# A two-layer graph network on one core: the start of the program in another order, and the edge norms split in two groups of four

## The chip, the core and the metric

The kernel runs on one core of a Trainium2 chip. The metric is the device time in microseconds (us) of one execution. The engines of a core work through their own lists of instructions, each strictly as written, and wait for each other by semaphores: TensorE (PE in the profile), VectorE (DVE), ScalarE (ACT), GpSimd (POOL) and SyncE (SP, which here only issues transfers). ScalarE and GpSimd issue transfers too.

## What is computed

There are 100,000 nodes with 128 features, 25,000 edges sorted by destination, and two layers, each added to its input after a layer norm and a relu. The reference, cut to what matters:

```python
h = maximum(layernorm(x), 0)                       # layer 0
m = relu(concat(h[src], h[dst], edge_attr) @ msg_W1 + msg_b1) @ msg_W2 + msg_b2
agg = segment_sum(m, dst)
u = relu(concat(h, agg) @ upd_W1 + upd_b1) @ upd_W2 + upd_b2
x = x + layernorm(h + u) * gamma + beta
h = maximum(layernorm(x), 0)                       # layer 1
m = relu(concat(h[src], edge_attr) @ W1a + b1a) @ W1b + b1b
agg = segment_sum(m, dst) / maximum(segment_count(dst), 1)
x = x + relu(concat(h, agg, u0) @ W2a + b2a) @ W2b + b2b
```

Only the rows that are a destination of some edge have an aggregate other than zero. So the kernel treats all nodes first as if they had none, and computes the rows with edges again beside them.

## The kernel before

**Tiling.** Nodes come in 98 *pairs* of 1024 rows (8 tiles of 128), edges in 49 *groups* of 512 (4 tiles). A first phase runs all pairs through both layers and, beside them, all edge groups through layer 0. A second phase runs the edge groups through layer 1 and scatters their rows over the output. The change touches the first phase alone, but for the loads of `W1as` and `W1bs`, which the second phase needs.

**Steps.** The first phase is one loop `for s in range(FIRST, END)`, from step -4 to step 102, written out once for each engine. In step `s` an engine does the parts of several pairs, and the order of the `if` blocks in its loop body is the order of its work. An edge group `k` takes an even step `2k` and the odd one behind it; so two steps, an even and an odd one, make a *period*. There is no planner: all order is written by hand.

**One step.** ScalarE normalizes and relus pair `s+1` into `n_xn` (`norm(..., X, ...)`, eight activations, semaphore `xn`). TensorE transposes it into PSUM `psT` (`hT_ps`); ScalarE copies it out with a relu (`hT`); TensorE multiplies with `upd_W1s` into `psU` (`u_ps`); ScalarE relus it into `n_uT` (`uT`); TensorE multiplies with `upd_W2s` into `psD` (`d_ps`). VectorE adds `n_xn`, to which GpSimd has added the bias row (`hb`), into `n_t` (`t`), takes statistics, and from them gets the scales and shifts of the step's norms (`variances`, a root on ScalarE into `an.sd`, `invert`); one such *batch* of 36 columns serves the norms of pairs and edges together. Then comes the affine part (L699, L707), GpSimd starts a transfer that adds `x`, and the pair's second norm follows (`X1`, semaphore `x1n`), transposed into `psT` (`h1T_ps`), copied (`h1T`), multiplied with `W2as` into `psV` and `psU` (`v1_ps`, `v0_ps`), relued, and multiplied with `W2bs` into `psD`.

**The edges in an even step.** ScalarE normalizes the gathered source rows (`XS` into `a_xsn`, four activations, `xsn`) and destination rows (`XD` into `a_xdn`, four, `xdn`), all at L531 as one row of eight in the trace. TensorE transposes both into the two halves of `psU` (`sd_ps`); these *edge transposes* wait for `xsn`, for `xdn`, and for `uT`, since `psU` still holds `u_ps` until ScalarE has read it. ScalarE then copies them into `a_sdT` (`sdT`), and its next work is the eight activations of the next pair's norm, which stand at the head of the following step.

**The start.** SyncE loads the edges' column lists (`dstc`, `srcc`, `nextc`), two pairs of `x`, and the row lists. GpSimd gathers edge rows as soon as the column lists are there. From the lists VectorE makes the run lengths and counts per destination in three pieces, `lists_first`, `lists_second`, `lists_third`, with small products on TensorE between them (`fold_first`, `fold_second`); the last piece splits a folded bias into bfloat16 parts, which SyncE moves to `msg_upd_rows`, and takes the reciprocal of the counts (L760), which only the second phase reads. `bias_split` does the like with another bias row.

## Time and profile before

| | us |
|---|---|
| median of 3 runs | 2338.21 |
| lowest, highest | 2336.64, 2338.73 |
| the profiled execution: its own time | 2340.09 |
| the profiled execution: span of the trace | 2338.3 |

| engine | busy, us | share of the span |
|---|---|---|
| TensorE, matmul | 2209.0 | 94% |
| VectorE | 1950.4 | 83% |
| GpSimd | 1877.9 | 80% |
| ScalarE | 1607.0 | 69% |

The busy share is a mean over stages. The chain of waits is the better view: followed back from the last instruction it says at each moment what the end was waiting for. "issue" in it is time for which the profile names no releaser; such a gap can still be a wait for a semaphore, and then the instruction that ended just ahead of it on another engine shows which.

### The profile page before, as it was taken

Reading aid. Unit: us, or ns where it says so; the run is one execution under the profiler, and the core shown is the slowest. Engines: PE = TensorE matmul, PEld = TensorE weight load, DVE = VectorE, ACT = ScalarE, POOL = GpSimd, SP = SyncE. Lnnn points to the kernel's source line nnn. Section 1 sums busy time; section 2 is a strip of 40 time slices with the busy share of each in tenths; the row PEclk is TensorE's granted clock in tenths of the full one; section 3 lists DMA queues with packets and bytes.
Section 4 is the critical chain, followed back from the end, with each engine's and each line's share of the span. In section 5 each row is a group of like instructions: output and inputs, shape, how many; then the busy total and the mean of one; then the engine's idle time right before and its main releaser. Section 6 shows DMA issues by size and latency. Waiting matters only on the chain.

```text
span 2338.3 us, 38040 instructions
## 1 busy us (share of the span) xinstructions
PE 2209.0 (94%) x11138; PEld 1446.2 (62%) x11138; DVE 1950.4 (83%) x7314; ACT 1607.0 (69%) x3092; POOL 1877.9 (80%) x1527
## 2 busy tenths in 40 slices
PE   3899999999999999999999999999968999999997
PEld 2566666666666666666666666666644555555554
DVE  7899999999999999999999999999847677677663
ACT  3688888888888888888888888888833433334332
POOL 5788888888888888888888888888627888888876
PEclk8999999999999999999999999999989999999999
DMA  5546555564655556465555646555444444444441
GB/s 147 142 135 175 165 157 159 163 182 142 175 164 157 159 164 183 140 175 163 157 159 163 183 139 176 163 158 150 126 132 125 140 132 132 134 140 132 133 132 55
DMA packets 185564, 351.16 MB, mean 150 GB/s; under 512 B 37833, under 2 KB 90839, under 8 KB 185358
## 3 DMA queue, kind: packets, MB, share of 16 engines
q1 hardware_dynamic: 131150, 245.61, 31.2%
q0 software_dynamic: 51744, 101.48, 19.9%
q8 instruction: 90, 1.47, 0.3%
q10 hardware_dynamic: 2464, 1.64, 0.2%
q14 instruction: 116, 0.95, 0.2%
HBM read 220.91 MB, written 129.25 MB: 150 GB/s over the span
## 4 chain that ended last, share of the span: by engine, by line
PE 81%; POOL 9%; issue 5%; DVE 2%; ACT 1%; DMA 1%; POOLq 0%; SPq 0%; ACTq 0%; DVEq 0%
PE psD L353 17%; PE psU L331 16%; PE psV L331 16%; PE psT L326 8%; PE psD L344 8%; POOL out L931 4%; POOL room L927 4%; PE psD L331 3%; PE psD L350 3%; PE psU L326 2%; PE psV L451 2%; PE psU L344 2%; PE psV L452 2%; PE psV L344 2%; PE psV L450 1%
## 5 line engine op out<-in xcount | busy, mean ns | idle before, releaser
L531 ACT ACTIVATE room<-room,an_shift,an_rstd 128x128 f32<-128x128 f32 x1568 | 623.1, 483 | 10.1 <-DVE an_shift L691 7.0
L672 DVE BATCH_NORM_STATS2 an_stats<-room 128x6 f32<-128x128 f32 x2352 | 481.4, 277 | 9.3 <-DMA room<-x 5.9
L353 PE MATMUL psD<-W2bs,room 128*128 128x128 f32 x3136 | 402.1, 281 | 0.0
L353 PEld LDWEIGHTS psD<-W2bs,room 128*128 128x128 f32 x3136 | 364.8, 191 | 44.4 <-issue 44.4
L931 POOL DMA_INDIRECT row_map_scratch<-edge_row,rowidx x196 | 294.2, 1501 | 59.7 <-issue 59.7
L326 PEld LDWEIGHTS psT<-ident,room 128*128 128x128 f32 x1960 | 230.4, 142 | 172.0 <-issue 163.4
L927 POOL DMA_INDIRECT src_row<-row_map_scratch,srcc x196 | 286.4, 1461 | 59.7 <-issue 59.7
L326 PE MATMUL psT<-ident,room 128*128 128x128 f32 x1960 | 256.3, 274 | 45.7 <-ACT room L531 25.1
L941 POOL TENSOR_TENSOR room<-room,free_b 128x1024 f32<-128x1024 f32 x98 | 232.2, 2369 | 38.1 <-DVE room L707 23.0
L521 ACT ACTIVATE room<-psT 128x1024 f32<-128x1024 f32 (+1 forms) x294 | 251.3, 873 | 11.2 <-PE psT L326 11.2
L927 POOL DMA_INDIRECT room<-x_scratch,src_row x196 | 197.0, 1005 | 75.8 <-issue 57.0
L931 POOL DMA_INDIRECT out<-room,rowidx x196 | 205.1, 1046 | 61.8 <-issue 52.6
L927 POOL DMA_INDIRECT a_room<-x,dstc x196 | 193.0, 985 | 61.7 <-issue 55.4
L927 POOL DMA_INDIRECT a_room<-x,srcc x196 | 193.2, 986 | 59.3 <-issue 59.2
L835 DVE TENSOR_TENSOR room<-room,psD 128x1024 f32<-128x1024 f32 x98 | 119.6, 1221 | 120.7 <-PE psD L344 120.7
L699 DVE SCALAR_TENSOR_TENSOR room<-room,an_mean,free_b 128x128 f32<-128x128 f32 x784 | 215.9, 346 | 1.7
L707 DVE SCALAR_TENSOR_TENSOR room<-room,an_rstd,free_b 128x128 f32<-128x128 f32 x784 | 213.7, 343 | 0.0
L522 ACT ACTIVATE room<-psV,cols 128x512 f32<-128x512 f32 x98 | 62.0, 684 | 214.6 <-PE psV L331 214.6
L344 PEld LDWEIGHTS psD<-upd_W2s,room 128*128 128x128 f32 x1568 | 189.9, 195 | 26.3 <-issue 23.5
L331 PE MATMUL psU<-room,upd_W1s 128*128 128x512 f32 x392 | 188.4, 604 | 13.9 <-ACT room L521 13.9
L344 PE MATMUL psD<-upd_W2s,room 128*128 128x128 f32 x1568 | 194.2, 278 | 1.2 <-ACT room L522 1.2
L331 PE MATMUL psV<-room,W2as 128*128 128x512 f32 x392 | 185.2, 595 | 3.1 <-ACT room L521 2.2
(118 smaller groups left out, 3943.9 us busy)
## 6 DMA issues: line engine op xcount, KB each, us to landing
room<-x SPq DMA_DIRECT2D x98, 512.0 KB
room<-x POOLq DMA_DIRECT2D x98, 512.0 KB, 6.3
x_scratch<-room SPq DMA_DIRECT2D x98, 512.0 KB, 3.4
out<-room SPq DMA_DIRECT2D x98, 512.0 KB, 4.2
a_room<-edge_attr_T SPq DMA_DIRECT2D x49, 256.0 KB, 3.5
a_same<-same_scratch SPq DMA_DIRECT2D x49, 256.0 KB, 3.2
x_scratch<-a_room SPq DMA_DIRECT2D x49, 256.0 KB, 4.6
room<-x_scratch SPq DMA_DIRECT2D x49, 256.0 KB, 3.0
```

Source lines behind the costliest of these rows:

```text
L326: last = pe.transpose(tile(ps, j), tile(src, j), ident[:, :])
L331: last = pe.matmul(ps, weights[:, row, h * P:(h + 1) * P], part, start=(k == 0), stop=(k == len(parts) - 1))
L344: last = pe.matmul(tile(ps, j), tile(part, j), weights[:, h, :], start=(h == 0), stop=(h == len(parts) - 1))
L353: last = pe.matmul(tile(ps, j), tile(part, j), weights[:, h, :], start=False, stop=(h == len(parts) - 1 and j == first + TILES - 1))
L521: return act.activation(out_, in_, ACT.Relu)
L531: last = act.activation(tile(dst, j), tile(src, j), func, bias=an.shift[r][:, c:c + 1], scale=an.rstd[r][:, c:c + 1])
L672: last = dve.bn_stats(norms.stats[b % 2][:, first + j, :], tile(src, j))
L699: last = dve.scalar_tensor_tensor(out=tile(t, j), in0=tile(t, j), scalar=an.mean[r][:, c:c + 1], in1=gamma_b, op0=ALU.subtract, op1=ALU.mult)
L707: last = dve.scalar_tensor_tensor(out=tile(dst, j), in0=tile(t, j), scalar=an.rstd[r][:, c:c + 1], in1=beta_b, op0=ALU.mult, op1=ALU.add)
L927: pool.indirect_dma_start(out=dst, out_offset=None, in_=table, in_offset=bass.IndirectOffsetOnAxis(ap=idx, axis=0)).then_inc(semaphore, 16)
L931: pool.indirect_dma_start(out=table, in_=src, in_offset=None, out_offset=bass.IndirectOffsetOnAxis(ap=idx, axis=0), bounds_check=n_nodes - ...
L941: return pool.tensor_tensor(tiles(t), tiles(t), row.unsqueeze(1).broadcast_to([P, n, P]), ALU.add)
```

## The change

- SyncE loads the first pair of `x` ahead of the lists; the second pair comes behind the row lists.
- ScalarE computes a root of a constant (`first_root`) among its first loads, which brings the table of the root function in then. The loads of `W1as` and `W1bs` move behind step -1.
- VectorE: `lists_first` stands behind the first `invert`; `lists_third` moves from the end of step -1 to the end of step 0, `bias_split` from the end of step 0 to the end of step 1; the reciprocal of the counts moves to the end of step 96, in a room of its own. SyncE's transfers of these move along.
- TensorE: `fold_first` stands behind the first `upd_W1s` product.
- GpSimd adds the bias row to the first pair in step -1, ahead of the gathers of that step.
- In every even step: ScalarE's four `XS` norms stand behind the root, ahead of `hT`; its four `XD` norms stand behind `uT`. TensorE's edge transposes stand behind the `upd_W2s` product instead of ahead of it.

The core of the diff:

```diff
+            load_x(0)
             sp.dma_start(dstc[:, :, :], dst_cols).then_inc(lists_in, 16)
             sp.dma_start(srcc[:, :, :], src_cols).then_inc(lists_in, 16)
-            load_x(0)
             sp.dma_start(nextc[:, :, :], next_cols).then_inc(next_in, 16)
-            load_x(1)
             sp.dma_start(dstr, dst_rows).then_inc(rows_in, 16)
             sp.dma_start(prevr, prev_rows).then_inc(rows_in, 16)
+            load_x(1)
...
# tensor: the block ahead of the upd_W2s product goes, and stands behind it
                     rows_product(psD, [n_uT[p % 2]], upd_W2s, 0, PAIR_TILES).then_inc(N["d_ps"], 1)
+                e = k
+                if even and edge(e):
+                    pe.wait_ge(A["xsn"], e + 1)
+                    if pair(s + 1):
+                        pe.wait_ge(N["uT"], s + 1 + 1)
+                    if pair(s - 3):
+                        pe.wait_ge(N["v0T"], s - 3 + 1)
+                    transposes(psU[:, 0:GROUP], a_xsn, TILES)
+                    pe.wait_ge(A["xdn"], e + 1)
+                    transposes(psU[:, GROUP:PAIR], a_xdn[e % 2], TILES).then_inc(A["sd_ps"], 1)
...
# scalar: at the start, then in the loop (root(s) is the former sqrt block)
+            act.wait_ge(const_ready, 1)
+            act.activation(first_root[:, :], eps[:, :], ACT.Sqrt, bias=eps[:, :], scale=1.0 / D)
...
+                if 0 <= s <= LAST_BATCH:
+                    root(s)
                 e = k
+                if even and edge(e):
+                    act.wait_ge(S["norms"], 2 * e - 1 + 3)
+                    if edge(e - 1):
+                        act.wait_ge(A["sd_ps"], e - 1 + 1)
+                    norm(2 * e - 1, XS, TILES, a_xsn, a_xs[e % 2]).then_inc(A["xsn"], 1)
...
                     relu(n_uT[p % 2][:, :], psU[:, :], col(UPD_B1)).then_inc(N["uT"], 1)
+                e = k
+                if even and edge(e):
+                    if edge(e - 2):
+                        act.wait_ge(A["t"], e - 2 + 1)
+                    norm(2 * e - 1, XD, TILES, a_xdn[e % 2], a_xd[e % 4]).then_inc(A["xdn"], 1)
...
# vector
-                if s == -2:
-                    lists_first()
...
                     invert(an, s % 2, S["link"], s + 3).then_inc(S["norms"], 1)
+                if s == -2:
+                    lists_first()
+                    dve.wait_ge(n_x_in[1], landed(1, 4))
+                    last = stats(an, s + 1, X, PAIR_TILES, n_x[1])
...
-                if s == -1:
+                if s == 0:
                     lists_third()
-                if s == 0:
+                if s == 1:
                     bias_split()
+                if s == NP - 2:
+                    dve.wait_ge(L["rcount"], 1)
+                    dve.reciprocal(rcount, rcount).then_inc(L["rcount"], 1)
...
# gpsimd
-                p = s
+                p = s if s > 0 else 0 if s == -1 else -1
```

The order on ScalarE in an even step of the steady part. Before (`room17` takes `hT`, `room12` the second norm, `a_room14` `XS`, `a_room6` `XD`, `room19` `uT`, `room20` `h1T`, `room26` `sdT`, `room8` the next pair's norm):

```order
L574 ACTIVATE an_sd0<-an_sumsq0,eps 128x36
L521 ACTIVATE room17<-psT 128x1024
L531 ACTIVATE room12<-room6,an_shift0,an_rstd0 128x128 x8
L531 ACTIVATE a_room14<-a_room0,an_shift1,an_rstd1 128x128 x4
L531 ACTIVATE a_room6<-a_room4,an_shift1,an_rstd1 128x128 x4
L522 ACTIVATE room19<-psU,cols 128x1024
L521 ACTIVATE room20<-psT 128x1024
L521 ACTIVATE room26<-psU 128x1024
L531 ACTIVATE room8<-room2,an_shift0,an_rstd0 128x128 x8
L522 ACTIVATE room24<-psV,b2a_full 128x1024
```

And now:

```order
L555 ACTIVATE an_sd0<-an_sumsq0,eps 128x36
L534 ACTIVATE a_room14<-a_room0,an_shift1,an_rstd1 128x128 x4
L524 ACTIVATE room17<-psT 128x1024
L534 ACTIVATE room12<-room6,an_shift0,an_rstd0 128x128 x8
L525 ACTIVATE room19<-psU,cols 128x1024
L534 ACTIVATE a_room6<-a_room4,an_shift1,an_rstd1 128x128 x4
L524 ACTIVATE room20<-psT 128x1024
L524 ACTIVATE room26<-psU 128x1024
L534 ACTIVATE room8<-room2,an_shift0,an_rstd0 128x128 x8
L525 ACTIVATE room24<-psV,b2a_full 128x1024
```

`XS` has moved ahead of `hT` and the second norm, `XD` from ahead of `uT` to behind it. Behind `sdT` the next pair's norm still comes at once.

The order on TensorE in the same step, from `u_ps` (`room17` with `upd_W1s`) to the next step's `hT_ps` (`room8`). Before:

```order
L331 MATMUL psU<-room17,upd_W1s 128x512 x2
L326 MATMUL psT<-ident,room12 128x128 x8
L326 MATMUL psU<-ident,a_room14 128x128 x4
L326 MATMUL psU<-ident,a_room6 128x128 x4
L344 MATMUL psD<-upd_W2s,room19 128x128 x8
L331 MATMUL psV<-room20,W2as 128x512 x2
L331 MATMUL psU<-room20,W2as 128x512 x2
L326 MATMUL psT<-ident,room8 128x128 x8
```

And now:

```order
L332 MATMUL psU<-room17,upd_W1s 128x512 x2
L327 MATMUL psT<-ident,room12 128x128 x8
L345 MATMUL psD<-upd_W2s,room19 128x128 x8
L327 MATMUL psU<-ident,a_room14 128x128 x4
L327 MATMUL psU<-ident,a_room6 128x128 x4
L332 MATMUL psV<-room20,W2as 128x512 x2
L332 MATMUL psU<-room20,W2as 128x512 x2
L327 MATMUL psT<-ident,room8 128x128 x8
```

The two rows of edge transposes (from `a_room14` and `a_room6`) and the product with `upd_W2s` have changed places; between the edge transposes and the next pair's transposes there are now two rows of products instead of three.

The order on VectorE at the start, around the addition that makes the first `t` (the row that writes from `psD`). Before, it stood behind all of `lists_third`, of which the rows ahead of it here are the last:

```order
L748 CAST msg_upd_parts<-msg_upd_f 1x128
L755 CAST counts_hi<-room23 49x512
L757 TENSOR_TENSOR counts_lo<-room23,counts_hi 49x512
L758 TENSOR_SCALAR room25<-room23 49x512
L760 RECIPROCAL room25<-room25 49x512
L835 TENSOR_TENSOR room10<-room8,psD 128x1024
```

Now it stands ahead of it, and these are the rows from it to the first three of `lists_third`:

```order
L845 TENSOR_TENSOR room10<-room8,psD 128x1024
L684 BN_STATS an_stats0<-room10 128x6 x8
L690 TENSOR_TENSOR an_diff0<-an_stats0 128x36
L691 TENSOR_TENSOR an_both0<-an_stats0 128x36
L693 SCALAR_TENSOR_TENSOR an_sq0<-an_diff0 128x36
L695 SCALAR_TENSOR_TENSOR an_mean0<-an_diff0,an_stats0 128x36
L698 TENSOR_TENSOR an_sumsq0<-an_sq0,an_both0 128x36
L684 BN_STATS an_stats1<-room3 128x6 x8
L701 RECIPROCAL an_rstd0<-an_sd0 128x36
L703 SCALAR_TENSOR_TENSOR an_shift0<-an_mean0,an_rstd0 128x36
L752 COPY msg_upd_W<-psV 128x128
L753 COPY msg_upd_f<-psV 1x128
```

The reciprocal over 49x512 no longer stands there at all; the affine part of the first pair follows behind `lists_third`.

## Rows read from the trace of the kernel before

**Rows 1.** The page: chain that ended last, share of the span by engine.

```profile
PE 81%; POOL 9%; issue 5%; DVE 2%; ACT 1%; DMA 1%; POOLq 0%; SPq 0%; ACTq 0%; DVEq 0%
```

**Rows 2.** Windows by stage: the steady stretch of phase one.

```profile
200.00:1600.00 1400.00, 1369.15 (x7522) 939.38 (x7522) 1295.46 (x5009) 1163.24 (x2261) 1191.17 (x903) 1.00 0.57 163
```

**Rows 3.** Groups by line, TensorE, 200 to 1600 us: the edge transposes (last: idle before).

```profile
L326 PE MATMUL psU<-ident,a_room 128*128 128x128 f32 x328 | 43.6, 276 | 30.9 <-issue 30.9
```

**Rows 4.** Chain of waits, 1000 to 1042 us: start, us, what; an even step.

```profile
1002.30 1.72 PE psU L331 x4
...
1004.89 0.78 issue
...
1006.74 1.79 PE psD L344 x16
1008.53 1.72 PE psV L331 x4
1010.25 1.72 PE psU L331 x4
1011.96 0.87 PE psT L326 x8
```

**Rows 5.** Timeline, 1000 to 1042 us: start, us, engine, line, tiles [idle before <- releaser].

```profile
1001.40 3.18 ACT L531 ACTIVATE a_room<-a_room,an_shift,an_rstd 128x128 f32<-128x128 f32 x8
...
1004.48 1.10 ACT L522 ACTIVATE room<-psU,cols 128x1024 f32<-128x1024 f32 x1
...
1005.68 1.06 PE L326 MATMUL psU<-ident,a_room 128*128 128x128 f32 x8 [0.78 <-issue]
...
1006.78 1.02 ACT L521 ACTIVATE room<-psU 128x1024 f32<-128x1024 f32 x1 [0.29 <-PE psU L326]
...
1007.70 3.17 ACT L531 ACTIVATE room<-room,an_shift,an_rstd 128x128 f32<-128x128 f32 x8
...
1021.77 1.12 ACT L522 ACTIVATE room<-psU,cols 128x1024 f32<-128x1024 f32 x1 [1.65 <-PE psU L331]
```

**Rows 6.** Timeline, 0 to 75 us: gathers, lists, first steps.

```profile
4.10 1.10 POOL L927 DMA_INDIRECT a_room<-x,dstc  x1 [2.62 <-DMA srcc<-src_cols]
...
17.39 1.65 DVE L672 BATCH_NORM_STATS2 an_stats<-a_room 128x6 f32<-128x128 f32 x8 [1.08 <-DMA a_room<-x,srcc]
...
22.51 0.29 DVE L730 COPY msg_W2T<-psV 128x128 f32<-128x128 f32 x1 [2.74 <-PE psV L363]
...
27.80 2.05 PE L344 MATMUL psD<-upd_W2s,room 128*128 128x128 f32 x16 [1.20 <-ACT room L522]
...
30.42 0.29 DVE L740 COPY msg_upd_W<-psV 128x128 f32<-128x128 f32 x1 [4.15 <-PE psV L375]
...
34.42 3.35 DVE L760 RECIPROCAL room<-room 49x512 f32<-49x512 f32 x1
...
37.69 1.15 DVE L835 TENSOR_TENSOR room<-room,psD 128x1024 f32<-128x1024 f32 x1
...
43.23 0.41 DVE L766 CAST bias_parts<-bias_rest 1x512 bf16<-1x512 f32 x1
...
45.09 2.17 DVE L699 SCALAR_TENSOR_TENSOR room<-room,an_mean,free_b 128x128 f32<-128x128 f32 x8
```

**Rows 7.** Timeline, 57 to 110 us: up to where TensorE is full.

```profile
57.88 2.22 DVE L699 SCALAR_TENSOR_TENSOR room<-room,an_mean,free_b 128x128 f32<-128x128 f32 x8
...
84.25 3.62 PE L344 MATMUL psD<-upd_W2s,room 128*128 128x128 f32 x16
...
91.55 1.04 PE L326 MATMUL psT<-ident,room 128*128 128x128 f32 x8
```

**Rows 8.** DMA issues, 0 to 60 us: size, median us from issue to landing.

```profile
dstc<-dst_cols SPq DMA_DIRECT2D x1, 98.0 KB, 2.4
...
nextc<-next_cols SPq DMA_DIRECT2D x1, 98.0 KB, 5.7
```

**Rows 9.** Timeline, 1676 to 1746 us: VectorE in step 97.

```profile
1690.32 1.22 DVE L835 TENSOR_TENSOR room<-room,psD 128x1024 f32<-128x1024 f32 x1 [2.86 <-PE psD L344]
```

More of the change, by code:

```diff
@@ L124, in build @@
         o_half = 2 * room.index(n_out[0])
-        samer, count, through, count2, ones_r, zeros_r, count3, rcount = (
-            half[k][0:EG, :] for k in (v_half, v_half + 1, v_half + 2, v_half + 3,
-                                       v_half + 4, v_half + 5, v_half + 6, v_half + 7))
+        samer, count, through, count2, ones_r, zeros_r = (half[v_half + k][0:EG, :] for k in range(6))
+        rcount = row_room("_rcount")
         dstr, prevr = (row_room(k, I32) for k in ("_dst", "_prev"))
@@ L434, in _ @@
                 e = k
-                if even and edge(e):
-                    pe.wait_ge(A["xsn"], e + 1)
-                    if pair(s + 1):
-                        pe.wait_ge(N["uT"], s + 1 + 1)
-                    if pair(s - 3):
-                        pe.wait_ge(N["v0T"], s - 3 + 1)
-                    transposes(psU[:, 0:GROUP], a_xsn, TILES)
-                    pe.wait_ge(A["xdn"], e + 1)
-                    transposes(psU[:, GROUP:PAIR], a_xdn[e % 2], TILES).then_inc(A["sd_ps"], 1)
                 if not even and edge(e):
@@ L595, in _ @@
                     norm(p + 2, X1, PAIR_TILES, n_x1n[p % 2], n_x1[p % 4]).then_inc(N["x1n"], 1)
-                e = k
-                if even and edge(e):
-                    act.wait_ge(S["norms"], 2 * e - 1 + 3)
-                    if edge(e - 1):
-                        act.wait_ge(A["sd_ps"], e - 1 + 1)
-                    norm(2 * e - 1, XS, TILES, a_xsn, a_xs[e % 2]).then_inc(A["xsn"], 1)
-                    if edge(e - 2):
-                        act.wait_ge(A["t"], e - 2 + 1)
-                    norm(2 * e - 1, XD, TILES, a_xdn[e % 2], a_xd[e % 4]).then_inc(A["xdn"], 1)
                 p = s + 1
@@ L850, in _ @@
                 p = s + 3
-                if pair(p):
+                if pair(p) and p != 1:
                     dve.wait_ge(n_x_in[p % 4], landed(p, 4))
```

58 lines of the change are left out of this document (31 added, 27 removed).

## The prediction

> **What bounds the kernel now.** I read the chain of waits first: 81% of the span stands on TensorE and 5% on "issue" [rows 1]. Then the windows: between 200 and 1600 us TensorE is busy 1369 of 1400 us at a granted clock of 1.00, which is its 2.4 GHz level [rows 2]. So in the long middle of phase one only idle time of TensorE can be won or lost. Third, the groups by line for that stretch: of the groups only one has idle time ahead of it, the edge transposes, 30.9 us over 328 matmuls, eight for each of 41 periods: 0.75 us a period [rows 3]. The profile calls it "issue", but the timeline shows what it is: `uT` on ScalarE runs from 1004.48 to 1005.58, and the transposes into `psU`, which must wait for it, begin at 1005.68 [rows 5]. `uT` itself had its input at 1004.02, the end of `u_ps` (1002.30 + 1.72) [rows 4]; it was late because ScalarE was still in the eight edge norms begun at 1001.40 [rows 5]. Last I read the timeline of the start, where TensorE waits mostly for VectorE's list work [rows 6, 7].
>
> **The steady part, step by step.** I count from T, the end of `u_ps` in an even step, to the end of the next step's `hT_ps`. Before: 1012.83 (1011.96 + 0.87) less 1004.02 is 8.81 us, the wait of 0.78 in it [rows 4].
>
> Now. With `XS` (half of 3.18 us) ahead of it, the second norm ends 1.6 us later than the 1001.5 or so at which it made way for the edge norms, at about 1003.1; that is ahead of T, and `XD` is behind `uT`. So `uT` starts 0.04 us after T (the gap from 1006.74 to 1006.78 [rows 5]), takes 1.10, and TensorE follows 0.10 later: T + 1.24. The wait is now ahead of `d_ps`, which needs `uT` just as the transposes do; it shrinks from 0.78 to 0.37 us (1.24 less the 0.87 of `h1T_ps`). That is the gain, 0.41 us a period.
>
> Then the other side. `d_ps` takes 1.79 us behind other work [rows 4] and took 2.05 behind a wait [rows 6]: T + 3.29. The edge transposes, with no wait of their own now (`XD` ends near T + 2.7), take 0.87 as the eight of `hT_ps` do: T + 4.16. ScalarE starts `sdT` 0.04 later, and from its start to the end of the next pair's norm were 4.09 us (1006.78 to 1007.70 + 3.17 [rows 5]): T + 8.29. TensorE meanwhile has only `v1` and `v0`, 2 times 1.72, and is through at T + 7.60. Before, `d_ps` lay there too, and the norm, done at 1010.87, came 1.09 us before `hT_ps` wanted it (1011.96). That cover is gone: TensorE now waits until T + 8.39, some 0.8 us, and `hT_ps` takes 1.06 behind a wait (as the edge transposes did [rows 5]): T + 9.45. That is 0.64 us longer than 8.81.
>
> Bounds for what restarts cost: if neither block is slower behind a wait, the end is T + 9.00, 0.19 us longer; if `hT_ps` alone is, T + 9.19, 0.38 longer. The trace has a row for each of the two behind a wait, the `d_ps` one from the start of the program, so I go near them and take 0.60.
>
> The odd step has no edge norms, and its order is unchanged, so it does not give this back. The even steps from 4 to 94 count: 46 times 0.60 is 27.6 us lost. GpSimd's addition to the edge rows waits for `sd_ps`, which comes about 1.4 us later than before after T; GpSimd is busy 1191 of 1400 us plus the issue gaps [rows 2]. If that made its node addition late, `t` and the second norm would follow; the second norm has 0.9 us to spare before T, so I cost it at nothing, at most at a few tenths a period.
>
> **The start.** (1) The column lists landed 2.4 us after issue with nothing ahead; `nextc`, issued behind the first `x`, took 5.7 [rows 8]. Now `dstc` and `srcc` stand behind it too, so GpSimd's first gather moves from 4.10 to about 7, and VectorE's first edge statistics, which waited for the gathers, from 17.39 to about 20.4 [rows 6]. That takes away what the earlier first norm and the early table load would bring: they leave VectorE and ScalarE waiting here. (2) From 17.39 to 26.27 (30.42 less its idle 4.15) VectorE did edge statistics, `lists_second`, the third pair; 2.74 of it waited for `fold_first` [rows 6], which is now long done. So 20.4 + 6.1 = 26.5 is where the first `t` can start, against 37.69: 11.2 us earlier. (3) Much of it is paid back. `lists_third` without the reciprocal (30.42 to 34.42, 4.0 us) now lies ahead of the first affine part: 26.5 + 5.5 (37.69 to 43.23) + 4.0 = 36.0 against 45.09. `bias_split` (43.23 to 45.09, 1.86) lies ahead of the second: 57.88 becomes about 50.7 [rows 6, 7], 7.2 us earlier. (4) At the last wait of the start, `d_ps` at 84.25 took 3.62 us, against 2.05, at a lower clock, and stood behind all sixteen norms and `uT`; with `XS` out of the way and a fuller TensorE I take 2.8 us more. So the `hT_ps` at 91.55 [rows 7] comes 10 us earlier. Bounds: 7, if (4) brings nothing; 13, if the gathers are not late.
>
> **The rest.** The reciprocal, 3.35 us [rows 6], moves into step 96. VectorE idles 2.86 us ahead of the next `t` there [rows 9], but the `out` additions in between release `psD` for the last `d_ps`; between 0 and 3.35, I take 1. The loads of `W1as` and `W1bs` and SyncE's list stores move behind other issues; their readers come steps or a phase later, so nothing. GpSimd's first bias addition goes ahead of gathers whose statistics lie behind the first affine part: nothing.
>
> Sum: -10 + 27.6 + 1 = +18.6 us on 2340.1 for the profiled execution, 1.9 above the median of the runs. On the median, 2338.2 + 18.6 = 2356.8: 2357 us.
>
> **Rivals.**
> - *ScalarE keeps up and only the gain is left.* Then 46 times 0.41 and the start are won: 2338.2 - 18.9 - 10 + 1 = 2310. For it: one wait is visibly shortened, and ScalarE is busy only 1163 of 1400 us [rows 2]. Against it: the norm must end within the 3.44 us of `v1` and `v0` behind the edge transposes, and the rows give 4.23 with both hand-overs. It decides at 3.44. 12%.
> - *Restarts are free.* 46 times 0.19 is 8.7, so 2338.2 - 10 + 8.7 + 1 = 2338. For it: both waits are under 1 us. Against it: the edge transposes took 1.06 behind a wait in every period, not 0.87 (43.6 us over 41 [rows 3]). 13%. The Trainium skill ("TensorE: Matmul & The Clock Gate", "Architectural detail: the array is 16× 32×32, not 1× 128×128") says that TensorE's queue can pull weight loads ahead of matmuls in flight; taken alone that would give this rival's 2338. The trace does not agree: it shows 1.06, since what is loaded is itself what the wait is for.
> - *The start brings little* because the late lists cost more than 3 us or GpSimd falls behind with its gathers: gain 2 instead of 10, 2365. 8%.
> - *The clock falls.* If each of the two waits left the next block at the lower level, as `d_ps` at 84.25 shows (3.62 against 2.05), that were 3.1 us a period, about 2500. Against it: the granted clock stays at 1.00 through 41 waits of 0.75 us, and the new ones are of that size. 4%. The Trainium skill (the same page, "A second HAM failure mode: psum-queue depth-cycling") tells of a kernel whose short idles between groups of matmuls made the clock swing between its levels; by that rule this rival would hold, and the trace so far shows no swing.
>
> **How the numbers follow.** The forecast has 63%; its own range, with 0.38 to 0.64 a period, 7 to 13 at the start and 0 to 3.35 at the end, is 2343 to 2364. With the restarts rival below and the start's rival above I give 2333 to 2368 for 8 in 10; out of it are the first and the last rival and tails. A measurement of this kernel tells changes above about 0.2%, 4.7 us. Slower by more: 63 + 8 + 4 = 75%. The free restarts split: 9% within, 4% faster. Faster in all 12 + 4 = 16%.
>
> **What would show it.** In the groups by line, 200 to 1600 us: about 0.37 us a period of idle ahead of `upd_W2s` products, none ahead of the edge transposes, and some 0.8 a period ahead of `psT` transposes, released by ScalarE's norm. The first `t` on VectorE near 26.5 and the fifth pair's `hT_ps` near 81.5; GpSimd's first gather near 7. The end of phase one is then some 18 us later. No idle time ahead of `psT` in the middle would make the forecast wrong at its main step.

## The result, and the profile after

The changed kernel took 2368.93 us (median of 4 runs, 2366.35 to 2370.97), the kernel before 2337.43 beside it (2336.21 to 2338.73): a ratio of 1.0134, with a 95% interval of 1.0119 to 1.015. It is 31.5 us slower where 18.6 were forecast, and lies 0.9 us above the upper end of the range given for 8 in 10, 2368 (4.9 above the forecast's own bounds). The profiled execution has a span of 2364.5 us and a time of its own of 2366.35; that of before had 2338.3 and 2340.09.

Where it went, by places that both traces have: the end of the fifth pair's `hT_ps` came 12.55 us earlier (80.04 against 92.59, [rows 7]); each of the 46 periods from there on is 0.86 us longer (34.95 against 34.09 on the mean), together 39.5; what comes behind them lost 2.05 more. So phase one, which ends with the last addition into `out`, ended at 1767.27 instead of 1738.27, 29.0 us later. Phase two took 597.2 us in this profiled execution and 600.0 in that of before, and between 593.9 and 599.3 in those of ten experiments. The change does not touch it; the traces account for the 29.0, and the other 2.5 of the medians' 31.5 lie within this spread.

The groups by line of the changed kernel on TensorE, 200 to 1600 us (busy us, mean ns | idle before, and what ended it), against [rows 3]:

```profile
L327 PE MATMUL psT<-ident,room 128*128 128x128 f32 x1280 | 168.1, 274 | 30.0 <-ACT room L534 30.0
L345 PE MATMUL psD<-upd_W2s,room 128*128 128x128 f32 x1280 | 160.0, 278 | 13.3 <-ACT room L525 13.3
L332 PE MATMUL psV<-room,msg_W1s 128*128 128x512 f32 x160 | 78.2, 611 | 0.1
...
L327 PE MATMUL psU<-ident,a_room 128*128 128x128 f32 x320 | 41.5, 273 | 0.0
```

The idle time ahead of the edge transposes is gone. Two take its place, over 40 periods each: 0.33 us ahead of the product with `upd_W2s`, ended by `uT`, and 0.75 ahead of the next pair's transposes, ended by its norm. These are the two waits of the prediction, in their places and close to their sizes (0.37 and 0.8).

The timeline of one period of the changed kernel on TensorE (start, us, ..., [idle before <- releaser]), against [rows 4]; the last row is the next period's edge transposes, 34.95 us later:

```profile
1015.42 2.05 PE L345 MATMUL psD<-upd_W2s,room 128*128 128x128 f32 x16 [0.33 <-ACT room L525]
1017.31 1.04 PE L327 MATMUL psU<-ident,a_room 128*128 128x128 f32 x8
...
1022.53 1.09 PE L327 MATMUL psT<-ident,room 128*128 128x128 f32 x8 [0.75 <-ACT room L534]
1023.62 1.96 PE L332 MATMUL psV<-room,msg_W1s 128*128 128x512 f32 x4
...
1052.26 1.04 PE L327 MATMUL psU<-ident,a_room 128*128 128x128 f32 x8
```

And ScalarE's in the same stretch, against [rows 5]:

```profile
1014.25 1.11 ACT L525 ACTIVATE room<-psU,cols 128x1024 f32<-128x1024 f32 x1 [1.24 <-PE psU L332]
1015.26 1.64 ACT L534 ACTIVATE a_room<-a_room,an_shift,an_rstd 128x128 f32<-128x128 f32 x4
...
1018.38 1.02 ACT L524 ACTIVATE room<-psU 128x1024 f32<-128x1024 f32 x1 [0.57 <-PE psU L327]
1019.30 3.18 ACT L534 ACTIVATE room<-room,an_shift,an_rstd 128x128 f32<-128x128 f32 x8
1022.38 1.10 ACT L525 ACTIVATE room<-psV,b2a_full 128x1024 f32<-128x1024 f32 x1
```

`sdT` begins at 1018.38 and the norm behind it ends at 1022.48, 4.10 us later; the transposes follow 0.05 later. One row further stands what the prediction did not follow: `v1T`, queued behind the norm, ends at 1023.48, only 0.14 us ahead of the end of `hT_ps` (1023.62), and the message product of the odd step writes into the `psV` that `v1T` reads. The chain of waits of the changed kernel has that product one period on, with the transposes ahead of it:

```profile
1057.48 1.09 PE psT L327 x8
1058.57 2.81 PE psV L332 x6
```

Before, the same six matmuls took 2.58 us:

```profile
1012.84 2.58 PE psV L331 x6
```

TensorE's weight loads (PEld) show where the 0.23 are. Before, the first load of that product follows the last one of the transposes (which ends at 1012.60) without a gap; in the changed kernel it begins 0.21 us behind it, and 0.12 behind the end of `v1T`. Before:

```profile
1012.57 0.30 PEld L331 LDWEIGHTS psV<-room,msg_W1s 128*128 128x128 f32 x2
```

And now:

```profile
1022.53 0.86 PEld L327 LDWEIGHTS psT<-ident,room 128*128 128x128 f32 x8 [1.58 <-ACT room L534]
1023.60 0.30 PEld L332 LDWEIGHTS psV<-room,msg_W1s 128*128 128x128 f32 x2 [0.21 <-issue]
```

So a period is accounted for: idle time 0.33 and 0.75 instead of 0.75; the `upd_W2s` product 2.05 instead of 1.79, the next pair's transposes 1.09 instead of 0.87, the message product 2.81 instead of 2.58, and the edge transposes 0.89 in the chain instead of 1.06. That is 0.33 + 0.26 + 0.22 + 0.23 - 0.17 = 0.87. More than half of the loss is busy time: blocks that run slower because they start behind a wait.

The clock played no part. The window by stage of the changed kernel, 200 to 1600 us, still has it at 1.00, the 2.4 GHz level, and 43.3 us of idle TensorE, which is the 30.0 and 13.3 above (columns, as in [rows 2]: the stretch, its length, the busy us of PE, PEld, DVE, ACT and POOL, each with its number of instructions, the granted clock, the DMA share, GB/s):

```profile
200.00:1600.00 1400.00, 1356.66 (x7326) 914.89 (x7325) 1265.55 (x4890) 1128.52 (x2204) 1158.79 (x883) 1.00 0.55 159
```

The page's chain by engine, against [rows 1], tells another story:

```profile
PE 63%; POOL 16%; ACT 9%; issue 8%; DVE 3%; DMA 1%; POOLq 0%; ACTq 0%; SPq 0%; DVEq 0%
```

TensorE lost 18 points, 8 of them to ScalarE and 7 to GpSimd: the chain runs from the late norm back to VectorE's `t`, to GpSimd's addition (L956) and to its gathers. If that were the cause, GpSimd would be the bound of the changed kernel. Experiment 6 below is about this.

The start of the changed kernel on the timeline, GpSimd's first gather, VectorE's edge statistics, first `t` and first two affine parts, against [rows 6, 7]:

```profile
6.05 1.10 POOL L942 DMA_INDIRECT a_room<-x,dstc  x1 [4.57 <-DMA srcc<-src_cols]
...
18.87 1.65 DVE L684 BATCH_NORM_STATS2 an_stats<-a_room 128x6 f32<-128x128 f32 x8 [4.74 <-DMA a_room<-x,srcc]
...
24.30 1.21 DVE L845 TENSOR_TENSOR room<-room,psD 128x1024 f32<-128x1024 f32 x1
...
33.71 2.16 DVE L711 SCALAR_TENSOR_TENSOR room<-room,an_mean,free_b 128x128 f32<-128x128 f32 x8
...
47.98 2.17 DVE L711 SCALAR_TENSOR_TENSOR room<-room,an_mean,free_b 128x128 f32<-128x128 f32 x8
```

The forecasts were 7, 20.4, 26.5, 36.0 and 50.7: all some 1 to 3 us too late. At the end of phase one, against [rows 9], the reciprocal and the product that then waits:

```profile
1707.61 3.33 DVE L886 RECIPROCAL row_rcount<-row_rcount 49x512 f32<-49x512 f32 x1
...
1716.39 2.02 PE L345 MATMUL psD<-upd_W2s,room 128*128 128x128 f32 x16 [2.35 <-DVE room L829]
```

### The profile page after: what moved, and what is told of

Read it like the earlier page. It is cut to its first block, busy times and chain, and to the rows that moved or that the text cites. A ratio compares the mean times of both kernels' runs of the same rounds, so it can differ in the third digit from the quotient of the medians.

```text
span 2364.5 us, 38039 instructions
## 1 busy us (share of the span) xinstructions
PE 2235.6 (95%) x11138; PEld 1445.7 (61%) x11138; DVE 1945.7 (82%) x7314; ACT 1599.7 (68%) x3093; POOL 1886.7 (80%) x1527
## 4 chain that ended last, share of the span: by engine, by line
PE 63%; POOL 16%; ACT 9%; issue 8%; DVE 3%; DMA 1%; POOLq 0%; ACTq 0%; SPq 0%; DVEq 0%
PE psD L354 14%; PE psV L332 11%; PE psU L332 11%; PE psD L345 7%; ACT room L534 6%; PE psT L327 6%; POOL out L946 4%; POOL room L942 4%; POOL src_row L942 3%; PE psD L332 3%; ACT room L525 3%; PE psD L351 2%; PE psV L444 2%; POOL a_room L942 2%; PE psU L345 2%
## 5 line engine op out<-in xcount | busy, mean ns | idle before, releaser
L942 POOL DMA_INDIRECT src_row<-row_map_scratch,srcc x196 | 300.8, 1535 | 59.7 <-issue 59.7
L946 POOL DMA_INDIRECT row_map_scratch<-edge_row,rowidx x196 | 281.1, 1434 | 59.7 <-issue 59.7
L942 POOL DMA_INDIRECT a_room<-x,dstc x196 | 198.0, 1010 | 63.6 <-issue 58.4
L956 POOL TENSOR_TENSOR room<-room,free_b 128x1024 f32<-128x1024 f32 x98 | 232.6, 2373 | 19.2 <-DVE room L719 11.4
L345 PE MATMUL psD<-upd_W2s,room 128*128 128x128 f32 x1568 | 199.3, 281 | 19.0 <-ACT room L525 16.7
L719 DVE SCALAR_TENSOR_TENSOR room<-room,an_rstd,free_b 128x128 f32<-128x128 f32 x784 | 213.6, 342 | 0.0
L525 ACT ACTIVATE room<-psU,cols 128x1024 f32<-128x1024 f32 x98 | 109.1, 1113 | 146.0 <-PE psU L332 146.0
```

The lines of the kernel that those rows point to most:

```text
L345: last = pe.matmul(tile(ps, j), tile(part, j), weights[:, h, :], start=(h == 0), stop=(h == len(parts) - 1))
L525: return act.activation(out_, in_, ACT.Relu, bias=bias)
L942: pool.indirect_dma_start(out=dst, out_offset=None, in_=table, in_offset=bass.IndirectOffsetOnAxis(ap=idx, axis=0)).then_inc(semaphore, 16)
L946: pool.indirect_dma_start(out=table, in_=src, in_offset=None, out_offset=bass.IndirectOffsetOnAxis(ap=idx, axis=0), bounds_check=n_nodes - ...
L956: return pool.tensor_tensor(tiles(t), tiles(t), row.unsqueeze(1).broadcast_to([P, n, P]), ALU.add)
```

## The experiments

Theory N, the prediction's: the edge reordering costs its two waits in every even step, the start gains. Theory G, the chain's: GpSimd, shifted by the later `sd_ps`, has become the bound. Of the twelve runs, 1 and 2 part the change in two, 3 and 4 part the edge reordering, 5 takes the newly seen term away, 6 tests theory G, 7 and 8 look for a better order, 9 to 12 take up what was still unproved of the end, the start and that better order.

**1. The start alone.** The changed kernel with the eight edge norms in one block ahead of `uT` and the edge transposes ahead of the `upd_W2s` product, as before.

```diff
                     norm(p + 2, X1, PAIR_TILES, n_x1n[p % 2], n_x1[p % 4]).then_inc(N["x1n"], 1)
+                e = k
+                if even and edge(e):
...
+                    norm(2 * e - 1, XS, TILES, a_xsn, a_xs[e % 2]).then_inc(A["xsn"], 1)
...
+                    norm(2 * e - 1, XD, TILES, a_xdn[e % 2], a_xd[e % 4]).then_inc(A["xdn"], 1)
...
                     transposes(psT, n_x1n[p % 2], PAIR_TILES).then_inc(N["h1T_ps"], 1)
+                e = k
+                if even and edge(e):
...
+                    transposes(psU[:, 0:GROUP], a_xsn, TILES)
+                    pe.wait_ge(A["xdn"], e + 1)
+                    transposes(psU[:, GROUP:PAIR], a_xdn[e % 2], TILES).then_inc(A["sd_ps"], 1)
```

> The changed kernel with the edge norms and the edge transposes back in their old order; only the start and the reciprocal are moved. Period means the two steps of one edge group. Theory N (the loss is the next pair's norm, late behind sdT, and what follows from it): period back to 34.08 us, all of the start kept: 2337.4 - 12.6 + about 2 for the reciprocal in step 96 = about 2327. Theory G (GpSimd's node addition is late, and the start's new order is what shifted it): period stays near 34.95, about 2368.

Measured: 2331.83 us against 2337.15, ratio 0.9973 (0.9963 to 0.9984), about 5 above the 2327 expected. The period is back at 34.09, and the old wait with it. From the second edge group on, its edge transposes come 7.6 to 8.1 us earlier than before; the end of phase one is 6.9 earlier (1731.35), the last 1 us lost at the reciprocal (a wait of 0.72 behind L827 in its trace). So the start by itself is worth about 8 us and not 12.55: the other 4.4 at the fifth pair are there only when the edge reordering is there too. In this kernel the product with `upd_W2s` of that place still took 3.55 us at the lower clock, as in [rows 7]; in the changed kernel it took 2.05.

**2. The edge reordering alone.** The kernel before, with only the splitting of the edge norms and the exchange on TensorE.

```diff
                     act.activation(an.sd[s % 2][:, :], an.sumsq[s % 2][:, :], ACT.Sqrt, bias=eps[:, :], scale=1.0 / D
                                    ).then_inc(S["sd"], 1)
+                e = k
+                if even and edge(e):
...
+                    norm(2 * e - 1, XS, TILES, a_xsn, a_xs[e % 2]).then_inc(A["xsn"], 1)
...
                     relu(n_uT[p % 2][:, :], psU[:, :], col(UPD_B1)).then_inc(N["uT"], 1)
+                e = k
+                if even and edge(e):
...
+                    norm(2 * e - 1, XD, TILES, a_xdn[e % 2], a_xd[e % 4]).then_inc(A["xdn"], 1)
```

> The kernel before with only the edge norms split in two groups of four and the edge transposes behind the upd_W2s product. Theory N: period 34.95, so 2337.4 + 47 x 0.87 = 2378, less 2 to 4 us at the last wait of the start: about 2375. Theory G, if the start is what shifted GpSimd: period near 34.08 or below, 2320 to 2340.

Measured: 2374.83 us, ratio 1.0162 (1.0145 to 1.0179), period 34.95. TensorE's waits, 200 to 1600 us (total, times, longest), are those of the changed kernel, 30.0 and 13.3:

```profile
PE psT L326 <- ACT room L532: 30.0, 40, 0.8
PE psD L344 <- ACT room L523: 13.3, 40, 0.3
```

So the whole loss is in the edge reordering, whatever the start does. The time came out as expected, but not all of its parts: at the fifth pair's `hT_ps`, which ends at 92.32 instead of 92.59, the reordering alone gains 0.3 us and not 2 to 4.

**3. The exchange on TensorE alone.** The changed kernel with the edge norms in one block ahead of `uT` (ScalarE's part of 1), the edge transposes still behind the product: of the diff of 1, the rows with `norm` alone.

```diff
+                    norm(2 * e - 1, XS, TILES, a_xsn, a_xs[e % 2]).then_inc(A["xsn"], 1)
...
+                    norm(2 * e - 1, XD, TILES, a_xdn[e % 2], a_xd[e % 4]).then_inc(A["xdn"], 1)
```

> The changed kernel with ScalarE's eight edge norms in one block ahead of uT again; TensorE keeps the edge transposes behind the upd_W2s product. Theory N: counted from T (end of u_ps), uT wait 0.78 ahead of d_ps, d_ps 2.05, transposes 0.87 to T + 4.57, sdT and norm to T + 8.70, hT_ps done at T + 9.84, and the 0.28 in the odd step stays: period about 35.4, 2337 - 12 + 47 x 1.3 = about 2387. Theory G: the edge norms do not touch GpSimd's addition, so the period stays at 34.95 or falls.

Measured: 2400.31 us, ratio 1.0268 (1.0248 to 1.0289), period 35.5 to 35.7. TensorE's waits:

```profile
PE psD L345 <- ACT room L525: 37.5, 39, 1.1
PE psT L327 <- ACT room L534: 29.3, 39, 0.8
```

`uT` is late by the whole block of norms again, the product waits for it, and the wait behind the norm stays. The direction is as expected, the time was 13 us higher: the period is 0.1 to 0.3 us longer than the 35.4 expected, and a first period of 40.67 was not foreseen.

**4. ScalarE's split alone.** The changed kernel with the edge transposes ahead of the product: of the diff of 1, the rows with `transposes` alone.

```diff
+                    transposes(psU[:, 0:GROUP], a_xsn, TILES)
...
+                    transposes(psU[:, GROUP:PAIR], a_xdn[e % 2], TILES).then_inc(A["sd_ps"], 1)
```

> The changed kernel with TensorE's edge transposes ahead of the upd_W2s product again; ScalarE keeps the two groups of four, XD behind uT. Theory N: the transposes start at T + 1.24, wait for XD to T + 2.7, end near T + 3.2; d_ps, v1, v0 to T + 8.45; sdT and the norm end at T + 7.8, ahead of that, so no wait of hT_ps and no extra in the odd step: period about 34.6, total about 2352. Theory G: d_ps and with it t come later than in the changed kernel, so the norm that waits for t is later: period 34.95 or more.

Measured: 2358.76 us, ratio 1.0091 (1.007 to 1.0111), period 34.79. TensorE's waits:

```profile
PE psU L327 <- ACT a_room L533: 34.4, 40, 0.9
PE psU L327 <- issue: 15.1, 40, 0.4
```

Now the transposes of `XS` wait for `uT` (0.38) and those of `XD` for their norm (0.86), and nothing waits ahead of `psT`: with the product between them and `hT_ps`, the norm keeps its cover. Both halves of the reordering lose, in different places; the period was 0.2 above the expected 34.6.

**5. The message product released earlier.** The changed kernel, but in odd steps `v1T` is written in two halves, and the message product, which needs `psV`'s first half free, waits for the first only.

```diff
-                        pe.wait_ge(N["v1T"], s - 3 + 1)
+                        pe.wait_ge(S["v1lo"], (s - 1) // 2)
...
-                    relu(n_v1T[p % 2][:, :], psV[:, :], b2a_full[:, 1:2]).then_inc(N["v1T"], 1)
+                    if even:
+                        relu(n_v1T[p % 2][:, :], psV[:, :], b2a_full[:, 1:2]).then_inc(N["v1T"], 1)
+                    else:
+                        relu(n_v1T[p % 2][:, 0:GROUP], psV_lo, b2a_full[:, 1:2]).then_inc(S["v1lo"], 1)
+                        relu(n_v1T[p % 2][:, GROUP:PAIR], psV_hi, b2a_full[:, 1:2]).then_inc(N["v1T"], 1)
```

> The changed kernel with v1T of the odd steps in two activations of 512 columns; the message product waits for the first only (it overwrites only that half of psV). Claim: 0.28 us a period is lost because v1T follows the late norm and ends just when TensorE is through with hT_ps, so that the weights of the message product cannot be loaded ahead and its block takes 2.81 instead of 2.58. If so: block 2.58, period 34.70, about 11 us under the changed kernel, 2357. If the 0.23 has another cause: period 34.95, 2368 or a little more.

Measured: 2357.80 us, ratio 1.0087 (1.0071 to 1.0104), 11.1 below the changed kernel; period 34.71. The chain of waits has the product at its old length, behind transposes that still come late:

```profile
1017.77 1.09 PE psT L327 x8
1018.86 2.58 PE psV L332 x6
```

and the weight loads follow one another without the gap:

```profile
1017.76 0.86 PEld L327 LDWEIGHTS psT<-ident,room 128*128 128x128 f32 x8 [1.58 <-ACT room L534]
1018.59 0.30 PEld L332 LDWEIGHTS psV<-room,msg_W1s 128*128 128x128 f32 x2
```

That is the term the prediction lacked, shown by itself: 0.24 us a period, 11 us in all.

**6. GpSimd unburdened.** The changed kernel with GpSimd's row-map transfers (eight a period in most of phase one) put behind its loop. Only its periods count: the whole took 2842.51 us.

```diff
-                g = s - SET_SLOT
-                if edge(g):
...
-                    for j in range(TILES):
-                        scatter(row_map, rowidx[:, g, j:j + 1], edge_row[:, g, j:j + 1], map_set[g % 4])
...
+            for g in range(EG):
+                for j in range(TILES):
+                    scatter(row_map, rowidx[:, g, j:j + 1], edge_row[:, g, j:j + 1], map_set[g % 4])
...
```

> The changed kernel with the eight row map transfers of each period taken out of GpSimd's loop and run behind it (some 500 us longer in all; only the period counts). Theory N: GpSimd's addition comes much earlier, yet the period stays at 34.95, with 0.75 of wait ahead of hT_ps. Theory G (the chain of waits names GpSimd's addition, then t, ahead of the norm): the norm starts earlier and the period falls, to 34.4 or less.

Measured: period 34.94 to 34.95, unchanged. TensorE's waits, and VectorE's for `t`:

```profile
PE psT L327 <- ACT room L534: 30.0, 40, 0.8
PE psD L345 <- ACT room L525: 13.2, 40, 0.3
```

```profile
DVE room L845 <- PE psD L345: 74.9, 40, 1.9
```

VectorE no longer waits for GpSimd, and the loss is all there. Theory G falls. The chain had put the start of ScalarE's late norm down to VectorE's `t`, which ended just ahead of it; but the norm stands behind `sdT` in ScalarE's own list, and that sets it.

**7. The XS norms a step earlier.** Experiment 1's kernel, with the four `XS` norms of an edge group in the odd step before, ahead of that step's `uT`; the four `XD` norms stay ahead of `uT` in the even step.

```diff
-                if even and edge(e):
+                e = k + 1 if s % 2 else 0
+                if s == 0 or s > 0 and not even and edge(e):
...
                     norm(2 * e - 1, XS, TILES, a_xsn, a_xs[e % 2]).then_inc(A["xsn"], 1)
+                e = k
+                if even and edge(e):
...
                     norm(2 * e - 1, XD, TILES, a_xdn[e % 2], a_xd[e % 4]).then_inc(A["xdn"], 1)
```

> The kernel of the first run (edge transposes ahead of the upd_W2s product) with the four XS norms moved into the odd step ahead, between the second norm and uT, where ScalarE idles 1.65 us; XD stays ahead of uT. Theory N: uT starts 0.04 behind its input, the wait shrinks from 0.75 to 0.37, and sdT and the next norm keep the cover of d_ps: period 33.7, 47 x 0.40 = 19 us under the first run, about 2312. If any shortening of the uT wait is given back behind sdT: 34.08 or more, 2331.

Measured: 2314.17 us, ratio 0.9898 (0.9881 to 0.9914): faster than both kernels. The period is 33.71 for the greater part, and 34.25 to 34.36 in three stretches of the first 750 us. In the first of them (211 to 348 us) VectorE waits up to 2.2 us for GpSimd's addition, and GpSimd for nothing but the 0.30 us gaps of its issues.

**8. And a product between.** That kernel, with `u_ps` of the next pair between the two halves of the `W2bs` product in even steps, so that ScalarE gets `uT`'s input earlier against the edge transposes.

```diff
                     for half_ in range(2):
+                        if half_ and between:
+                            first_product(s + 1)
                         biased_rows_product(psD, [n_v0T[p % 2], n_v1T[p % 2]], W2bs, TILES * half_).then_inc(N["o_ps"], 1)
                 p = s + 1
-                if pair(p):
...
-                    pair_product(psU, upd_W1s, 0, 0, n_hT[p % 2]).then_inc(N["u_ps"], 1)
+                if pair(p) and not between:
+                    first_product(p)
```

> The same, and in even steps TensorE does u_ps between the two halves of the W2bs product, so that uT is ready long before it is wanted. Theory N: no wait of TensorE is left in the steady part, period 34.08 - 0.95 = 33.15, 47 x 0.95 = 45 us under the first run, about 2287. If GpSimd is then the bound (it waits for almost nothing already): period between 33.15 and 34.08.

Measured: 2311.33 us, ratio 0.9887 (0.987 to 0.9903): the lowest median here, but not clear of experiment 7's. Of the two cases expected it is the second. The period is 33.15 in early stretches and mostly 34.07 to 34.1 in the second half. There VectorE waits for GpSimd, whose own list shows none but the 0.30 us gaps of its issues: its pace is the bound. VectorE's waits, 200 to 1600 us:

```profile
DVE room L852 <- POOL room L963: 69.7, 57, 2.2
```

**9. The reciprocal in pieces.** The changed kernel with the reciprocal cut in eight, one piece in each of steps 10 to 17.

```diff
-                if s == NP - 2:
+                if 10 <= s < 18:
...
-                    dve.reciprocal(rcount, rcount).then_inc(L["rcount"], 1)
+                    part = slice((s - 10) * 64, (s - 9) * 64)
+                    dve.reciprocal(rcount[:, part], rcount[:, part]).then_inc(L["rcount"], 1)
```

> The changed kernel, with the reciprocal of the counts cut into eight pieces of 49x64, one in each of the steps 10 to 17, instead of one of 49x512 in step 96. If the reciprocal is what makes the last period of phase one 36.94 us instead of 34.95, the last period is 34.95, nothing changes in the pieces' own periods (VectorE has idle time there), and the time is 2.0 us lower, about 2367. If that last period is long for another reason (the ramp-down of the loop, the out additions that GpSimd no longer delays), it stays at 36.9 and the time at 2369.

Measured: 2375.58 us, ratio 1.0174 (1.0158 to 1.0189), 6.6 slower than the changed kernel. The last period is 34.95, as expected: the reciprocal was the late loss. But the four periods of steps 10 to 17 took 38.55, 36.37, 38.65 and 36.1, together 9.9 us more, for eight pieces of 0.54. The expectation that VectorE's idle time hides them was wrong. GpSimd's timeline in the first of these periods, and VectorE's:

```profile
263.17 5.65 POOL L947 DMA_INDIRECT row_map_scratch<-edge_row,rowidx  x1 [0.30 <-issue]
...
282.79 4.11 POOL L947 DMA_INDIRECT row_map_scratch<-edge_row,rowidx  x1 [0.30 <-issue]
```

```profile
261.05 0.54 DVE L887 RECIPROCAL row_rcount<-row_rcount 49x64 f32<-49x64 f32 x1
...
263.52 2.17 DVE L719 SCALAR_TENSOR_TENSOR room<-room,an_rstd,free_b 128x128 f32<-128x128 f32 x8
...
275.17 1.22 DVE L845 TENSOR_TENSOR room<-room,psD 128x1024 f32<-128x1024 f32 x1 [3.33 <-POOL room L957]
```

GpSimd issues most transfers in about 1 us; here two of one period took 5.65 and 4.11, where the changed kernel at this place has one of 4.3. GpSimd waited for next to nothing in that stretch, VectorE waited 3.33 for its addition, and TensorE 1.54 for VectorE's `out` addition. The pieces seem to have shifted VectorE's affine rows against GpSimd's issues; no run isolates that.

In the two longer of the four periods the clock took part too. At the end of the first, TensorE idled 0.76 us, did one block of transposes (246.98 to 248.07) and idled 1.54; then the granted clock was 0.50, the 1.2 GHz level, and the `upd_W2s` product took 3.46 us. At the end of the third it was the same (0.75 and 1.54 us idle, 3.42 for the product). At the end of the second and of the fourth a wait of 1.54 and of 1.23 stood alone, and the product took 2.02 both times. The product of the first and of the second, and the window of the first (columns as in [rows 2]):

```profile
249.61 3.46 PE L345 MATMUL psD<-upd_W2s,room 128*128 128x128 f32 x16 [1.54 <-DVE room L829]
...
287.37 2.02 PE L345 MATMUL psD<-upd_W2s,room 128*128 128x128 f32 x16 [1.54 <-DVE room L829]
```

```profile
250.00:252.80 2.80, 2.80 (x15) 2.80 (x14) 2.57 (x14) 0.37 (x1) 2.48 (x3) 0.50 0.02 0
```

That is 1.4 us more for the product, twice; how much of the 9.9 it makes, beside GpSimd's issues, is not separated.

**10. The column lists first.** The changed kernel with `dstc` and `srcc` loaded ahead of the first pair of `x`, as before.

```diff
-            load_x(0)
             sp.dma_start(dstc[:, :, :], dst_cols).then_inc(lists_in, 16)
             sp.dma_start(srcc[:, :, :], src_cols).then_inc(lists_in, 16)
+            load_x(0)
```

> The changed kernel with the two column lists loaded ahead of the first pair of x, as before; all else as changed. If the late lists cost the start what the prediction says, GpSimd's first gather comes near 4 us instead of 6.05, the first edge statistics near 17 instead of 18.87, the first t up to 2 us earlier, and the fifth pair's transposes up to 2 us earlier than 80.04: 2367 to 2369. If the first x load sets the start after all, the gathers come earlier, but the first norm later (8.17 to about 11), and the fifth pair's transposes come no earlier or later than 80.04: 2369 or above.

Measured: 2369.38 us, ratio 1.0142 (1.0127 to 1.0158), no change against 1.0134. The timeline has the gathers and statistics 2 us earlier, and the rest no better:

```profile
4.15 1.10 POOL L942 DMA_INDIRECT a_room<-x,dstc  x1 [2.68 <-DMA srcc<-src_cols]
...
16.86 1.62 DVE L684 BATCH_NORM_STATS2 an_stats<-a_room 128x6 f32<-128x128 f32 x8
...
24.76 1.22 DVE L845 TENSOR_TENSOR room<-room,psD 128x1024 f32<-128x1024 f32 x1
```

The first `t` is 0.46 us later, and the fifth pair's `hT_ps` starts at 80.04 instead of 78.94. So loaded first, `x` is worth at least as much to the start as the lists. The edit moves both at once; what the late lists cost by themselves is not shown.

**11. Experiment 8 with GpSimd unburdened** as in 6 (the same diff as there; only its periods count, 2759.1 us in all).

> The kernel with the first upd_W1s product between the two halves of the W2bs product in even steps, and with GpSimd's row-map transfers put behind its loop (so only its periods count; the whole gets some 475 us longer at the end of phase one). If GpSimd's own pace of 34.1 us is what took the gain from the middle of that kernel, the period is now 33.15 throughout, the waits ahead of the edge transposes are gone all along, and VectorE's additions no longer wait for GpSimd. If the second norm is late for another reason (ScalarE's or VectorE's order), the period goes back to 34.1 after the first few, as without this edit.

Measured: period 33.14 or 33.15 from the third on to the end, and no wait on TensorE at all between 200 and 1600 us. The window from 700 to 1600 us (columns as in [rows 2]):

```profile
700.00:1600.00 900.00, 900.00 (x4979) 619.08 (x4978) 854.48 (x3313) 770.96 (x1494) 462.39 (x382) 1.00 0.57 165
```

TensorE is busy 900 of 900 us. So it was GpSimd's pace that took 0.94 us from most periods of experiment 8's second half.

**12. Both late edits on experiment 8.** The reciprocal in pieces (9) and the lists first (10), by the diffs shown there.

> The edge norms of the odd step ahead of the first relu, the first upd_W1s product between the halves of the W2bs product in even steps, the reciprocal in eight pieces, and the column lists ahead of the first x. Sum on the 2311.3 of the same kernel without the last two edits: 0.7 to 2.0 us less for the reciprocal (its row in the kernel with the old edge order waited 0.72, in the changed one 2.35), and -2 to +2 for the lists. So 2307 to 2313 against 2337 before, a ratio of about 0.988.

Measured: 2323.18 us, ratio 0.995 (0.9936 to 0.9963): 12 us slower than experiment 8, and a miss. The four periods with the pieces took 36.76 and three times 37.3 where experiment 8 had 135.1 us for the four: 13.5 us, the price of the pieces once more, here with the clock at 1.00 in all four and GpSimd again waiting for nothing but its issue gaps. The reciprocal's share held: from the last edge transposes to the end of phase one it took 50.8 us instead of 52.5. That of the lists cannot be told apart.

## Why the prediction was wrong, point by point

The direction and the main mechanism, the two new waits, held; one step failed, and it put the result outside the range.

- **The failed step: "The odd step has no edge norms, and its order is unchanged, so it does not give this back."** It was used as if the odd step could not lose either, and the term, 0.60 us a period, stops at the end of its `hT_ps`. The order is unchanged, but ScalarE arrives late: `v1T` stands behind the norm that sets `hT_ps`. The odd step lost 0.23 to 0.24 us more (2.81 against 2.58; experiment 5), so the term was 0.86 instead of 0.60 (0.62 from the even step, 0.24 from the odd one), and 46 times the difference is 12 us. The upper bound, 0.64, was one of the counted segment alone.
- **From T to the end of `hT_ps`.** Forecast 9.45 against 8.81. Measured 1023.62 less T, 1014.23 (the end of `u_ps`, 1012.50 + 1.73 in its chain), that is 9.39. Right, and so were the pieces: `uT` 0.02 behind T, a wait of 0.33, the product 2.05, the norm through 4.10 behind `sdT`'s start, a wait of 0.75, transposes 1.09. The step lost 0.58 in these two traces; experiment 5's period of 34.71 is 0.62 above before, and the term taken for it was 0.60.
- **GpSimd costed at nothing.** Right for the changed kernel (experiment 6), though its chain of waits says otherwise.
- **The start, -10.** Measured -12.55, in the range of 7 to 13. Terms (2) and (3) came out 2 to 3 us early: the lists, with 4.74 us of wait ahead of the statistics, were late by less than reckoned (the gather at 6.05, not 7). Term (1)'s reading, that the late lists take away what the early norm would bring, is open: with the lists early and `x` late the fifth pair came 1.1 us later (experiment 10), so the early `x` brings at least as much as the late lists cost. Term (4), 2.8, which rests on `XS` being out of the way, came to 2.65 (12.55 less the 9.90 by which the second affine part came earlier). But it is no gain of the edge reordering by itself: without it 4.4 of the 12.55 are missing (experiment 1), and alone it brings 0.3 (experiment 2).
- **The rest, +1.** The reciprocal cost the last period 2.0 us (36.94 against 34.95; experiment 9), inside the bounds of 0 to 3.35. Taking the single mid value near 1 was low.
- **The rivals.** *ScalarE keeps up* fell: 30.0 us of idle ahead of `psT`. *Restarts are free* fell: 2.05 and 1.09 behind waits. But the reason given there, that "what is loaded is itself what the wait is for", is not what the rows show: before, the edge norms ended at 1004.58, and the load of the transposes that read them began at 1005.65, behind the end of `uT` (1005.58), which frees `psU`. In the message product too the wait is for `psV`, and not for what is loaded. Whoever goes by that reason passes over the odd step, where the loaded data are long ready. The rule quoted there from the Trainium skill ("TensorE: Matmul & The Clock Gate", "Architectural detail: the array is 16× 32×32, not 1× 128×128"), that weight loads can be pulled ahead of matmuls in flight, agrees with the trace where the wait has ended in time: loads follow each other without a gap in experiment 5, and with 0.21 us in the changed kernel, where the wait ends 0.14 us before the block ahead does. *The start brings little* fell. *The clock falls* fell for the changed kernel: 1.00 through 40 periods with two waits each. It is no empty rival, though: in experiment 9 the same product stood twice at the lower level, behind waits of 0.76 and 1.54 us close together.

With 0.86 for 0.60 and the other terms as forecast the sum would have been 2338.2 - 10 + 39.5 + 1 = 2368.7, against 2368.9 measured. That it fits so closely is luck: the start was 2.55 off, the end 1.05 the other way, and phase two varies by some us from one execution to the next.

## What to carry to other kernels

When one engine becomes late for another, follow the late engine's list past the wait you have priced: what stands behind the late instruction is late too, and it may meet its reader in the next step. Moving a wait off one block gains only if the new place has cover on both sides; here the cure was to move half the norms a step earlier (experiment 7), where ScalarE was idle, instead of exchanging the blocks that waited. And before trusting the chain of waits on who is to blame, lighten the engine it names: in experiment 6 the period did not move, in experiment 11 it fell from 34.09 to 33.15.

## What the runs showed of the hardware

- A semaphore wait that ends before the block ahead of it has ended can still cost time: with 0.14 us to spare, the product behind it took 2.81 us instead of 2.58, and the profile names hardly any idle time of the matmuls for it (0.1 us over 40 periods), only 0.21 us ahead of each first weight load.
- GpSimd's issue of an indirect transfer takes about 1 us with 0.3 between two of them, but some take 2.3 to 5.65 us. In three stretches (800 to 1000 us of the changed kernel, 250 to 400 of experiment 9, 1000 to 1200 of experiment 8) every long one, 30 in all, overlapped VectorE's L719 (L726 in experiment 8), whose instructions read two SBUF operands each; 32 issues that overlapped it were short. The Trainium skill ("SBUF — State Buffer", "Who interferes with whom") says that a VectorE instruction with two SBUF inputs contends with a GpSimd instruction that reads SBUF; the overlap agrees, the short ones and the length of 4.3 us beside rows of 2.18 are not explained by it. What sets the length stays open.
- The granted clock fell to 0.50, the 1.2 GHz level, behind idle times of 0.76 and 1.54 us with one block of 1.09 between them, and stayed at 1.00 behind 1.54 or 1.23 alone (experiment 9), and behind 0.33 and 0.75 with more than 5 us of work between them in every period of the changed kernel.
- Eight VectorE instructions of 0.54 us, put where VectorE had idle time in every step, cost 9.9 us in one kernel and 13.5 in another: idle time in a loop of engines that wait for each other is not free. In both GpSimd's issues were longer, and in the first the clock fell twice.
